# The second layer's W1 and W3 turned by VectorE and an exchange through DRAM, their residues formed by GpSimd

## The chip, the cores and the metric

The kernel runs on one core of one Trainium2 chip. The metric is the device time of one execution in microseconds (us), lower is better; of each kernel the median of several executions is given. A core has a matrix engine (TensorE, PE in the profile, with its weight loads as PEld), VectorE (DVE), ScalarE (ACT), GpSimd (POOL), and SyncE (SP), which in this kernel issues every DMA, in program order. The engines run side by side and wait for one another only through semaphores. SBUF is the on-chip memory of 128 partitions; PSUM holds what TensorE writes.

## The reference

The input `x` has 4 sequences of 512 rows with 256 features, all float32. Two blocks are applied one after the other, each of the form

```python
xn = layernorm(x)
x  = x + attn(xn) * silu(ffn(xn))
# ffn, the same in both blocks, with H = 1024, D = 256:
hidden = silu(xn @ W1.T) * (xn @ W3.T)      # W1, W3: (H, D)
out    = fwht(hidden) @ W2.T                # Walsh-Hadamard over H; W2: (D, H)
```

In block 0 `attn` is a recurrent form from a zero state, which comes down to one 256x256 matrix on `xn` and an RMS norm. In block 1 it is a causal attention of one head, after a second normalisation with gamma and beta. Each block has weights of its own.

## The kernel before

**Arithmetic.** TensorE multiplies reduced-precision numbers (fp32r). Each operand is therefore kept as two parts: `hi`, the rounded copy that ScalarE writes, and `lo`, the residue `value - hi`. A product is three matmuls, hi*hi, hi*lo and lo*hi (`mm3`, L329 to L331). `W1T`, `W3T` hold W1 and W3 transposed, both parts of each: the feature index on the partitions, the hidden index along the free dimension. Of the up product TensorE computes a chunk of 128 hidden units at a time for all 512 rows of a sequence, with 12 matmuls of 512 columns, 6 for each weight (`up_chunk`). The Walsh-Hadamard transform is folded into W2 beforehand: inside 128 by a matmul with a Hadamard matrix (`pair_hadamard`), across chunks by additions and subtractions on GpSimd (`butterfly`).

**Groups.** The work goes by sequences: groups 0 to 3 are block 0 of sequences 0 to 3, groups 4 to 7 block 1. In group n (1 to 3) TensorE runs, in this order: the eight down chunks of the group before into `O` (the gate), eight up chunks into the two halves of `GU`, and the recurrent matrix (`recurrent_mix`). `up_chunk` c waits for VectorE's product of chunk c-2, because it overwrites that half of `GU`; `recurrent_mix` waits for the product of chunk 6. Group 4 begins with six down chunks and then waits for `zt_ready`, the second-normalised rows turned and split in two parts, whose lo part GpSimd writes (L1172).

**The weights of the second block** come in during groups 1 to 3 as four pairs of chunks (pairs 4 to 7 in the code, `PAIRS + 0` to `PAIRS + 3`): `load_pair` fetches 256 rows of W1 and W3 and 256 columns of W2 into slot `i % 2` of `stage`. TensorE turns them in between the up chunks: `next_pair` (after up chunk 2 of each group, and for pair 6 after up chunk 4 of group 2) turns 4 blocks of 128x128 of W1 and 4 of W3 into the PSUM tile `T`; ScalarE writes their hi parts (`pair_hi`, L612) and VectorE their lo parts (`pair_lo`, L782). `next_pair_w2`, `next_hadamard`, `nat_hi`, `nat_lo` and `pair_u` do the same for W2, through `O`. The next load into a slot is issued by SyncE when TensorE has turned the pair in it (`w_tr`, `w2_tr`).

**The exchange that is there already.** The normalised rows of the next group and the gate are turned without TensorE: VectorE transposes 32x32 blocks into `GX` (`x_turn` L861 for rows, `gate_flip` L913 for the gate), SyncE writes `GX` to DRAM (`scatter`, L227, 512 KB in 1 KB pieces), waits until it has landed, and reads it back into `sT` with four DMAs of 128 KB, one per 32 partitions (`gather`, L232). `GX` and `sT` are each one buffer, used in turn by gate and rows. The rows in `sT` are then split by ScalarE (`x_hi`, L650) and VectorE (`x_lo`, L867).

**VectorE in an up chunk.** After the product of chunk c (`hf<-hf,GU`, L904) and the residue of the hidden values of chunk c-1 (L782) comes `between_chunks`: statistics of the next sequence at c = 1, the gate's product at c = 2, `nat_lo` and `pair_lo` at c = 3, `normalise` and `x_turn` at c = 4, `pair_u` (and in group 1 `nat_lo` of a second pair, in group 2 `pair_lo` of one) at c = 5, in group 1 another `pair_u` at c = 7. The order of work on every engine is the order written in the code.

Of the kernel before, what the change touches and what calls it, by code (L numbers as in the profile page):

```python
# [32 lines left out]
def two_block_kernel(nc, x_in, W_in, W_out, A_theta, B_real, B_imag, C_real, C_imag, norm_w,  # L33
# [27 lines left out]
    with ExitStack() as ctx:  # L61
# [97 lines left out]
        xT = [[XT[:, a, k, :] for k in range(KC)] for a in (0, 1)]  # L159
        def blocks_of(a, c0, c1):  # L160

            return ZP[:, a, c0 * P:c1 * P].rearrange("p (c q b) -> p c q b", q=QUADS, b=Q)
# [16 lines left out]
        c2_turned = sem("c2_turned")  # L179

# [31 lines left out]
        def _(sp):  # L212
# [45 lines left out]

            def spread_c2(m):

                sp.wait_ge(c2_turned, m + 1)
                sp.dma_start(c2_line, c2T[:, :]).then_inc(c2_out, 16)
                sp.wait_ge(c2_out, 16 * m + 16)
                sp.dma_start(c2B[:, :].rearrange("p (q r) -> p q r", q=QUADS),
                             c2_line.rearrange("(a q b) c -> a q (b c)", a=1, q=QUADS)[:, :, 0:P].broadcast_to([P, QUADS, P])).then_inc(c2_in, 16)
# [27 lines left out]
            for n in range(1, NB):  # L293
                move_gate(n - 1)
                if n < 3:
                    sp.wait_ge(w_tr, 2 * PAIRS + 2 * n)
                    sp.wait_ge(w2_tr, PAIRS + n)
                    load_pair(1, n + 1, stage[:, (n + 1) % 2, :, :], stage_loaded[(n + 1) % 2])
                if n == NB - 1:
                    spread_c2(0)  # L300
                move_rows(n + 1)
            move_gate(NB - 1)
# [23 lines left out]
        def _(pe):  # L326
# [41 lines left out]

            def next_pair(i):

                pe.wait_ge(w_lo, 2 * i)
                pair_transposes(i, stage[:, i % 2, :, :], stage_loaded[i % 2], 16 * (i // 2 + 1))
# [152 lines left out]
            def block0_group(n):  # L525
                pe.wait_ge(u_ready, PAIRS + (0, 2, 3)[n - 1])
                for i in range(HC):
                    down_chunk(0, n - 1, i)
                for c in range(HC):
                    up_chunk(0, n, c, False)  # L530
                    if c == 2:
                        pe.wait_ge(gateT_ready, 2 * n)
                        next_pair(PAIRS + (0, 1, 3)[n - 1])
                        next_pair_w2(PAIRS + (0, 2, 3)[n - 1])
                    if c == 4:
                        next_hadamard(PAIRS + (0, 2, 3)[n - 1])
                        if n == 1:
                            next_pair_w2(PAIRS + 1)
                        if n == 2:
                            next_pair(PAIRS + 2)  # L540
                    if c == 6 and n == 1:
                        next_hadamard(PAIRS + 1)
                recurrent_mix(n)

            def block1_group(n, prev_layer):
# [30 lines left out]
                if prev_layer == 0:  # L576
                    pe.wait_ge(w_lo, 4 * PAIRS)
# [31 lines left out]
        def _(act):  # L609
# [4 lines left out]
            def pair_hi(l, i, j, bank=T):  # L614

                for w, WT in enumerate((W1T[l], W3T[l])):
                    hi(WT[:, 0, :, bass.ds(2 * P * j, 2 * P)], bank[:, w, :].rearrange("p (k h) -> p k h", k=KC),
                       w_tr, 2 * i + w + 1, w_hi)

# [93 lines left out]
            def block0_group(n):  # L713
                act.wait_ge(hid_ready, 8 * n)
                squares(n - 1)
                x_hi(n)
                gate(n - 1)
                act.wait_ge(ssq_ready, 4 * n)
                for c in range(HC):
                    chunk(n, c, False)  # L720
                    if c == 3:
                        j = (0, 1, 3)[n - 1]
                        pair_hi(1, PAIRS + j, j)
                        nat_hi(PAIRS + (0, 2, 3)[n - 1], w2nat)
                    if c == 5 and n == 1:
                        nat_hi(PAIRS + 1, w2nat)
                    if c == 5 and n == 2:
                        pair_hi(1, PAIRS + 2, 2)
                hid_hi_chunk(n, HC - 1)
# [48 lines left out]
        def _(dve):  # L778
# [75 lines left out]

            def x_turn(n):

                dve.wait_ge(xn_ready, n + 1)
                if n > 1:
                    dve.wait_ge(gate_out, 16 * (n - 1))
                for k in range(KC):  # L860
                    dve.transpose(rows_gx[:, :, k, :].rearrange("p j (t b) -> p t j b", t=TILES),  # L861
                                  rows2[n % 2][:, :, k * P:(k + 1) * P].rearrange("p t (j a) -> p t j a", j=QUADS)).then_inc(rows_turned, 1)
# [61 lines left out]
            def between_chunks(n, c, last=False):  # L924
# [3 lines left out]
                if n < NB:  # L928
                    if c == 3:
                        nat_lo(PAIRS + (0, 2, 3)[n - 1], w2nat)  # L930
                        j = (0, 1, 3)[n - 1]
                        pair_lo(1, PAIRS + j, j)
                    if c == 5:
# [4 lines left out]
                        if n == 2:  # L938
                            pair_lo(1, PAIRS + 2, 2)
                    if c == 7 and n == 1:  # L940
                        pair_u(1, PAIRS + 1, 1)
                if c == (1 if n < NB else 0) and not last:
# [6 lines left out]
                if c == 4 and not last:  # L949
# [142 lines left out]
        def _(pool):  # L1092
# [42 lines left out]

            def rms_of(n):
# [22 lines left out]
            def block0_group(n):  # L1159
# [4 lines left out]
                add_to_x(n - 1, (n - 1) * TILES)  # L1164
                for j in ((0, 1), (2,), (3,))[n - 1]:
# [65 lines left out]
```

## Time and profile before

| what | value |
|---|---|
| time, median of 3 runs | 369.46 us (369.0 to 369.72) |
| the profiled execution | 369.02 us, span 367.2 us |
| PE busy | 359.4 us, 98% of the span |
| DVE busy | 247.4 us, 67% |
| ACT busy | 164.3 us, 45% |
| POOL busy | 88.5 us, 24% |
| DMA | 34.12 MB by the DMA queue, 93 GB/s over the span to and from HBM |
| TensorE clock granted | full in all 40 slices |

The span runs from the first to the last recorded instruction of the profiled execution; what is beyond it up to the measured time (369.02 - 367.2 = 1.8 us) lies before and after. Busy is the time in which an engine has an instruction in it. A matmul row gives a duration (0.39 us for 512 columns) that is longer than the distance to the next start (0.23 us), because matmuls are pipelined; distances between starts are what TensorE's time is made of.

### The profile page before, as it was taken

How to read it: one execution, taken by the hardware profiler on the slowest of the kernel's cores; microseconds unless marked ns; L12 is line 12 of the kernel's file. 1: busy time of each engine (PE TensorE's matmuls, PEld its weight loads, DVE VectorE, ACT ScalarE, POOL GpSimd, SP SyncE). 2: the span in 40 equal slices, each digit the busy share in tenths (PEclk: the TensorE clock that was granted, in tenths of full speed). 3: DMA queues.
4: the chain of work that ended last, by engine and by line, in shares of the span. 5: the costliest groups of instructions: out<-in, count | busy, mean ns of one | idle time of the engine just before them, and what ended most of it. 6: DMA issues, size and time to landing. Idle time of an engine off the chain costs nothing.

```text
span 367.2 us, 5050 instructions
## 1 busy us (share of the span) xinstructions
PE 359.4 (98%) x1849; PEld 305.6 (83%) x1849; DVE 247.4 (67%) x479; ACT 164.3 (45%) x319; POOL 88.5 (24%) x112
## 2 busy tenths in 40 slices
PE   6999999999999999999999999999999999999996
PEld 3788888887888888888888888888888888888895
DVE  4679955696459843886648994588735887356542
ACT  2645371254144523546274664545435364353601
POOL 1142710133105110724807020060300603004002
PEclk9999999999999999999999999999999999999999
DMA  7996210323032302021043410533305334054001
GB/s 234 281 317 196 75 42 0 119 83 114 2 114 87 116 0 88 28 89 59 27 156 77 115 30 2 186 73 106 97 3 185 72 89 114 2 173 113 30 1 57
DMA packets 37920, 34.43 MB, mean 94 GB/s; under 512 B 5380, under 2 KB 37384, under 8 KB 37896
## 3 DMA queue, kind: packets, MB, share of 16 engines
q1 hardware_dynamic: 37896, 34.12, 30.8%
q8 instruction: 14, 0.23, 0.3%
q14 instruction: 10, 0.08, 0.1%
HBM read 21.99 MB, written 12.12 MB: 93 GB/s over the span
## 4 chain that ended last, share of the span: by engine, by line
PE 89%; DVE 7%; DMA 1%; issue 1%; SPq 0%; ACT 0%; DVEq 0%
PE GU L329 18%; PE GU L331 18%; PE GU L330 18%; PE O L329 8%; PE O L330 8%; PE O L331 8%; PE T L336 1%; DVE hid L782 1%; DVE hf L904 1%; DVE rows L922 1%; DMA stage<-in_L_ffn_W 1%; PE O L405 1%; PE T L329 1%; PE T L331 1%; PE T L330 1%; PE O L336 1%
## 5 line engine op out<-in xcount | busy, mean ns | idle before, releaser
L669 ACT ACTIVATE hf<-GU 128x512 f32<-128x512 f32 x64 | 38.2, 599 | 87.5 <-DVE hid L782 53.5
L904 DVE TENSOR_TENSOR hf<-hf,GU 128x512 f32<-128x512 f32 x64 | 43.6, 681 | 37.0 <-PE GU L331 31.4
L329 PE MATMUL GU<-XT,W1T 128*128 128x512 f32 x128 | 51.0, 398 | 0.7 <-DVE XT L782 0.7
L331 PE MATMUL GU<-XT,W1T 128*128 128x512 f32 x128 | 50.0, 391 | 0.0
L330 PE MATMUL GU<-XT,W1T 128*128 128x512 f32 x128 | 49.9, 390 | 0.0
L329 PE MATMUL GU<-XT,W3T 128*128 128x512 f32 x128 | 49.9, 390 | 0.0
L331 PE MATMUL GU<-XT,W3T 128*128 128x512 f32 x128 | 49.8, 389 | 0.0
L330 PE MATMUL GU<-XT,W3T 128*128 128x512 f32 x128 | 49.8, 389 | 0.0
L782 DVE TENSOR_TENSOR hid<-hf,hid 128x512 fp32r<-128x512 f32 x64 | 48.1, 752 | 0.5
L329 PE MATMUL O<-hid,W2hi 128*128 128x512 f32 x112 | 44.0, 393 | 0.0
L330 PE MATMUL O<-hid,W2hi 128*128 128x512 f32 x112 | 43.7, 390 | 0.0
L331 PE MATMUL O<-hid,W2lo 128*128 128x512 f32 x112 | 43.6, 389 | 0.0
L612 ACT ACTIVATE hid<-hf 128x512 fp32r<-128x512 f32 x64 | 40.0, 624 | 6.4 <-DVE hf L904 6.4
L1146 POOL TENSOR_TENSOR X<-X,rows 128x256 f32<-128x256 f32 x28 | 23.8, 880 | 22.5 <-DVE rows L922 22.5
L329 PEld LDWEIGHTS GU<-XT,W1T 128*128 128x128 f32 x128 | 24.0, 188 | 5.7 <-DVE XT L782 0.9
L331 PEld LDWEIGHTS GU<-XT,W1T 128*128 128x128 f32 x128 | 24.0, 188 | 5.2
L330 PEld LDWEIGHTS GU<-XT,W3T 128*128 128x128 f32 x128 | 24.0, 188 | 5.1
L331 PEld LDWEIGHTS GU<-XT,W3T 128*128 128x128 f32 x128 | 24.0, 188 | 5.1
L1117 POOL TENSOR_TENSOR vtmp<-varb,ln_eps 128x4 f32<-128x4 f32 x8 | 1.6, 204 | 110.4 <-DVE varb L842 110.4
L329 PEld LDWEIGHTS GU<-XT,W3T 128*128 128x128 f32 x128 | 24.0, 188 | 5.1
L330 PEld LDWEIGHTS GU<-XT,W1T 128*128 128x128 f32 x128 | 24.1, 188 | 4.4
L329 PEld LDWEIGHTS O<-hid,W2hi 128*128 128x128 f32 x112 | 21.0, 188 | 4.9 <-DVE hid L782 0.3
(182 smaller groups left out, 719.2 us busy)
## 6 DMA issues: line engine op xcount, KB each, us to landing
stage<-in_L_ffn_W SPq DMA_DIRECT2D x24, 256.0 KB, 5.5
swap_rows<-GX SPq DMA_DIRECT2D x7, 512.0 KB, 3.7
sT<-swap_rows SPq DMA_DIRECT2D x28, 128.0 KB, 2.7
swap_gate<-GX SPq DMA_DIRECT2D x7, 512.0 KB, 2.9
sT<-swap_gate SPq DMA_DIRECT2D x28, 128.0 KB, 2.6
swap_p<-PX SPq DMA_DIRECT2D x4, 640.0 KB, 3.2
PL<-swap_p SPq DMA_DIRECT2D x16, 160.0 KB, 3.2
X<-in_L_attn_x SPq DMA_DIRECT2D x1, 1536.0 KB, 9.8
```

The lines of the kernel that those rows point to most:

```text
L329: pe.matmul(o, lhs(0), rhs(0), start=start, stop=False)
L330: pe.matmul(o, lhs(0), rhs(1), start=False, stop=False)
L331: return pe.matmul(o, lhs(1), rhs(0), start=False, stop=stop)
L336: last = pe.transpose(bank[:, b * P:(b + 1) * P], src, ident[:, :])
L405: last = pe.matmul(O[:, 0, k * D:(k + 1) * D], win[:, m, k * P:(k + 1) * P], woutT[:, m, :], start=(m == 0), stop=(m == MC - 1))
L612: act.activation(dst, src, ACT.Copy).then_inc(done, 1)
L669: act.activation(hf[:, c % 2, :], GU[:, c % 2, 0, :], ACT.Silu).then_inc(silu_done, 1)
L782: dve.tensor_tensor(dst, src, hi_part.bitcast(F32), ALU.subtract).then_inc(done, 1)
L904: dve.tensor_tensor(hf[:, c % 2, :], hf[:, c % 2, :], GU[:, c % 2, 1, :], ALU.mult).then_inc(mul_done, 1)
L922: dve.tensor_tensor(st, st, turned[:, :, t, :, :].rearrange("p j k a -> p k j a"), ALU.mult).then_inc(prod_ready, 1)
L1117: pool.tensor_tensor(vtmp[:, :], varb[:, :], ln_eps[:, :], ALU.add).then_inc(rstd_step, 1)
L1146: pool.tensor_tensor(xt, xt, rows2[n % 2][:, t, :], ALU.add).then_inc(combined, 1)
```

## The change

Three things are changed, for groups 1 to 3 alone.

1. W1 and W3 of pairs 4 to 7 are no longer turned by TensorE. VectorE transposes their 32x32 blocks from `stage` into `GX` (`w_turn`), SyncE exchanges them through a new DRAM tensor `swap_w` (`move_w`) back into the same slot of `stage`, ScalarE writes the hi parts from there in four instructions of 256 columns (`landed_hi`), and GpSimd the lo parts, also in four (`landed_lo`).
2. The places in the order of work shift: `w_turn` comes after chunk 1 (pair 6: after chunk 3 of group 2), `landed_hi` after chunk 5 (pair 6: chunk 7), the statistics move from chunk 1 to chunk 0, `x_turn` from chunk 4 to chunk 5, and on GpSimd `landed_lo` stands between `add_to_x` and `pair_butterfly`.
3. On SyncE `move_w` stands between the gate's and the rows' exchange; the load of pairs 6 and 7 is issued behind `move_rows` and waits for `w1_lo`, the lo parts of the pair that had the slot. Layer 1 waits for `w1_lo` where it waited for `w_lo`.

```diff
@@ -157,6 +157,20 @@
         xT = [[XT[:, a, k, :] for k in range(KC)] for a in (0, 1)]
+        def slot_of(i):
+            return stage[:, i % 2, 0:2, :].rearrange("p w f -> p (w f)").rearrange("p (q f) -> p q f", q=QUADS)
+        def w_landed(i, w, k):
+            half = slot_of(i).rearrange("p q (w a k b) -> p q w a k b", w=2, a=2, k=KC)
+            return half[:, :, w, :, k, :].rearrange("p q a b -> p a q b")
+        def w_part(a, i, w, k):
+            j = i - PAIRS
+            return (W1T, W3T)[w][1][:, a, k, 2 * P * j:2 * P * (j + 1)].rearrange("p (a q b) -> p a q b", a=2, q=QUADS)
@@ -177,6 +191,8 @@
         c2_turned = sem("c2_turned")
+        w_turned, w_out, w_moved, w1_hi, w1_lo = sem("w_turned"), sem("w_out"), sem("w_moved"), sem("w1_hi"), sem("w1_lo")
+        swap_w = nc.dram_tensor("swap_w", [QUADS, P, 4 * 2 * Q], F32).ap()
@@ -255,6 +271,16 @@
+            def move_w(i):
+                sp.wait_ge(w_turned, 2 * (i - PAIRS) + 2)
+                if i > PAIRS:
+                    sp.wait_ge(w_moved, 64 * (i - PAIRS))
+                scatter(swap_w, w_out)
+                sp.wait_ge(w_out, 16 * (i - PAIRS) + 16)
+                for j in range(QUADS):
+                    sp.dma_start(slot_of(i)[j * Q:(j + 1) * Q], swap_w[j].rearrange("(q b) f -> b q f", q=QUADS)).then_inc(w_moved, 16)
@@ -292,13 +318,15 @@
                 move_gate(n - 1)
-                if n < 3:
-                    sp.wait_ge(w_tr, 2 * PAIRS + 2 * n)
-                    sp.wait_ge(w2_tr, PAIRS + n)
-                    load_pair(1, n + 1, stage[:, (n + 1) % 2, :, :], stage_loaded[(n + 1) % 2])
+                for j in ((0,), (1, 2), (3,))[n - 1]:
+                    move_w(PAIRS + j)
                 if n == NB - 1:
                     spread_c2(0)
                 move_rows(n + 1)
+                if n < 3:
+                    sp.wait_ge(w1_lo, 2 * KC * n)
+                    sp.wait_ge(w2_tr, PAIRS + n)
+                    load_pair(1, n + 1, stage[:, (n + 1) % 2, :, :], stage_loaded[(n + 1) % 2])
             move_gate(NB - 1)
@@ -365,11 +393,6 @@
-            def next_pair(i):
-                pe.wait_ge(w_lo, 2 * i)
-                pair_transposes(i, stage[:, i % 2, :, :], stage_loaded[i % 2], 16 * (i // 2 + 1))
@@ -530,14 +553,11 @@
                         pe.wait_ge(gateT_ready, 2 * n)
-                        next_pair(PAIRS + (0, 1, 3)[n - 1])
                         next_pair_w2(PAIRS + (0, 2, 3)[n - 1])
...
                         if n == 1:
                             next_pair_w2(PAIRS + 1)
-                        if n == 2:
-                            next_pair(PAIRS + 2)
                     if c == 6 and n == 1:
@@ -574,7 +594,7 @@
                 if prev_layer == 0:
-                    pe.wait_ge(w_lo, 4 * PAIRS)
+                    pe.wait_ge(w1_lo, 2 * KC * PAIRS)
                 for c in range(HC):
@@ -616,6 +636,13 @@
+            def landed_hi(i):
+                act.wait_ge(w_moved, 64 * (i - PAIRS) + 64)
+                for w in (0, 1):
+                    for k in range(KC):
+                        act.activation(w_part(0, i, w, k), w_landed(i, w, k), ACT.Copy).then_inc(w1_hi, 1)
@@ -719,13 +746,13 @@
                     if c == 3:
-                        j = (0, 1, 3)[n - 1]
-                        pair_hi(1, PAIRS + j, j)
                         nat_hi(PAIRS + (0, 2, 3)[n - 1], w2nat)
                     if c == 5 and n == 1:
                         nat_hi(PAIRS + 1, w2nat)
-                    if c == 5 and n == 2:
-                        pair_hi(1, PAIRS + 2, 2)
+                    if c == 5:
+                        landed_hi(PAIRS + (0, 1, 3)[n - 1])
+                    if c == 7 and n == 2:
+                        landed_hi(PAIRS + 2)
                 hid_hi_chunk(n, HC - 1)
@@ -852,11 +879,25 @@
+            def w_turn(i, n):
+                for w in (0, 1):
+                    dve.wait_ge(stage_loaded[i % 2][w], 16 * (i // 2 + 1))
+                dve.wait_ge(gate_out, 16 * n)
+                if i > PAIRS:
+                    dve.wait_ge(w_out, 16 * (i - PAIRS))
+                gx = GX[:, :, :, :, :].rearrange("p j t k a -> p j (t k a)").rearrange("p j (w c b) -> p j w c b", w=2, b=Q)
+                for w in (0, 1):
+                    dve.transpose(gx[:, :, w, :, :].rearrange("p j c b -> p c j b"),
+                                  stage[:, i % 2, w, :].rearrange("p (c j a) -> p c j a", j=QUADS, a=Q)).then_inc(w_turned, 1)
...
                     dve.wait_ge(gate_out, 16 * (n - 1))
+                if 1 < n <= NB:
+                    dve.wait_ge(w_out, 16 * (1, 3, 4)[n - 2])
                 for k in range(KC):
@@ -926,27 +967,27 @@
                 if n < NB:
+                    if c == 1:
+                        w_turn(PAIRS + (0, 1, 3)[n - 1], n)
                     if c == 3:
                         nat_lo(PAIRS + (0, 2, 3)[n - 1], w2nat)
-                        j = (0, 1, 3)[n - 1]
-                        pair_lo(1, PAIRS + j, j)
+                        if n == 2:
+                            w_turn(PAIRS + 2, n)
                     if c == 5:
...
                         if n == 1:
                             nat_lo(PAIRS + 1, w2nat)
-                        if n == 2:
-                            pair_lo(1, PAIRS + 2, 2)
                     if c == 7 and n == 1:
                         pair_u(1, PAIRS + 1, 1)
-                if c == (1 if n < NB else 0) and not last:
+                if c == 0 and not last:
                     stats(n + 1, ((n + 1) % NB) * TILES)
...
                     normalise(n + 1, ((n + 1) % NB) * TILES)
-                if c == 4 and not last:
+                if c == (5 if n < NB else 4) and not last:
                     x_turn(n + 1)
@@ -1133,6 +1174,13 @@
+            def landed_lo(i):
+                for w in (0, 1):
+                    for k in range(KC):
+                        pool.wait_ge(w1_hi, 2 * KC * (i - PAIRS) + KC * w + k + 1)
+                        pool.tensor_tensor(w_part(1, i, w, k), w_landed(i, w, k), w_part(0, i, w, k).bitcast(F32), ALU.subtract).then_inc(w1_lo, 1)
@@ -1162,6 +1210,8 @@
                 add_to_x(n - 1, (n - 1) * TILES)
+                for j in ((0,), (1, 2), (3,))[n - 1]:
+                    landed_lo(PAIRS + j)
                 for j in ((0, 1), (2,), (3,))[n - 1]:
```

## Rows read from the trace of the kernel before

**Rows 1.** The page: busy time by engine, and the chain that ended last.
```profile
PE 359.4 (98%) x1849; PEld 305.6 (83%) x1849; DVE 247.4 (67%) x479; ACT 164.3 (45%) x319; POOL 88.5 (24%) x112
...
PE 89%; DVE 7%; DMA 1%; issue 1%; SPq 0%; ACT 0%; DVEq 0%
```

**Rows 2.** TensorE's waits, whole run: us in total, times, longest.
```profile
PE O L355 <- DVE w2nat L782: 0.6, 1, 0.6
```

**Rows 3.** TensorE in order of time: start, us, engine, line, operation [idle before].
```profile
70.69 1.03 PE L336 MATMUL T<-ident,stage 128*128 128x128 f32 x8
71.56 0.60 PE L336 MATMUL O<-ident,stage 128*128 128x128 f32 x4
71.91 0.48 PE L329 MATMUL GU<-XT,W1T 128*128 128x512 f32 x1
...
83.41 0.39 PE L330 MATMUL GU<-XT,W3T 128*128 128x512 f32 x1
83.64 0.39 PE L331 MATMUL GU<-XT,W3T 128*128 128x512 f32 x1
84.61 0.47 PE L355 MATMUL O<-w2nat,hadmR 128*128 128x512 f32 x1 [0.59 <-DVE w2nat L782]
...
116.83 0.39 PE L356 MATMUL O<-w2nat,hadmR 128*128 128x512 f32 x1
117.29 1.09 PE L336 MATMUL T<-ident,stage 128*128 128x128 f32 x8
118.14 0.48 PE L329 MATMUL GU<-XT,W1T 128*128 128x512 f32 x1
...
174.78 0.39 PE L329 MATMUL GU<-ZT,AR 128*128 128x512 f32 x1
```

**Rows 4.** Groups of instructions from 57 to 167 us: busy, mean ns, idle before.
```profile
L336 PE MATMUL T<-ident,stage 128*128 128x128 f32 x32 | 4.2, 274 | 0.1
...
L782 DVE TENSOR_TENSOR W1T<-T,W1T 128x512 fp32r<-128x512 f32 x4 | 2.7, 678 | 0.0
```

**Rows 5.** VectorE in order of time.
```profile
80.79 1.31 DVE L861 STREAM_TRANSPOSE GX<-rows 128x512 f32<-128x512 f32 x2
82.02 0.65 DVE L904 TENSOR_TENSOR hf<-hf,GU 128x512 f32<-128x512 f32 x1
...
83.79 0.68 DVE L782 TENSOR_TENSOR w2nat<-O,w2nat 128x512 fp32r<-128x512 f32 x1
...
84.98 0.94 DVE L782 TENSOR_TENSOR hid<-hf,hid 128x512 fp32r<-128x512 f32 x1
...
158.47 1.31 DVE L861 STREAM_TRANSPOSE GX<-rows 128x512 f32<-128x512 f32 x2
```

**Rows 6.** ScalarE in order of time.
```profile
169.07 1.15 ACT L650 ACTIVATE XT<-sT 128x512 fp32r<-128x512 f32 x2 [1.37 <-DMA sT<-swap_rows]
```

**Rows 7.** Busy time by stretch, PE, PEld, DVE, ACT, POOL: group 2's up chunks.
```profile
101.60:126.40 24.80, 24.72 (x119) 20.42 (x119) 19.90 (x40) 11.33 (x22) 6.50 (x8) 1.00 0.34 107
```

**Rows 8.** GpSimd in order of time.
```profile
84.63 0.74 POOL L1099 TENSOR_TENSOR U<-U 128x256 f32<-128x256 f32 x1
...
171.67 2.66 POOL L1172 TENSOR_TENSOR ZT<-zfull,ZT 128x512 fp32r<-128x512 f32 x2 [2.60 <-ACT ZT L612]
```

**Rows 9.** Line 867 on VectorE: shortest, median and longest in ns.
```profile
L867 DVE TENSOR_TENSOR XT<-sT,XT x14: 684/1287/1777, 58.0 to 311.0; 128x512 fp32r<-128x512 f32 x14
```

**Rows 10.** SyncE's queue in order of time: DMA issues.
```profile
82.12 0.37 SPq L227 DMA_DIRECT2D swap_rows<-GX  x1
85.07 1.75 SPq L232 DMA_DIRECT2D sT<-swap_rows  x4
...
158.64 0.38 SPq L264 DMA_DIRECT2D c2B<-c_line  x1
159.80 0.36 SPq L227 DMA_DIRECT2D swap_rows<-GX  x1
164.82 1.74 SPq L232 DMA_DIRECT2D sT<-swap_rows  x4
```

## The prediction

> **What bounds the kernel now.** I read the page's busy shares first. TensorE is busy for 98% of the span and makes up 89% of the chain that ended last, VectorE 7%; DMA, ScalarE and GpSimd hardly appear [rows 1]. So time falls only where TensorE has fewer instructions or waits less. Then TensorE's waits: behind the first microseconds there is one in the whole run, 0.6 us for VectorE's `w2nat` residue in group 1 [rows 2]. Then TensorE in order of time at each place that the diff touches [rows 3]: starts of 512-column matmuls are 0.23 us apart, and the batches of weight transposes stand between two up chunks with nothing beside them, so they lie on the path in full. Since TensorE is full from there to the end, what is taken from it in groups 1 to 3 should reach the end unchanged, unless something that is now just early becomes late. The reader should look for the margins of those things.
>
> **What goes from TensorE.** 32 transposes of 128x128 in four batches of 8 [rows 4]. A batch in front of the W2 transposes costs the distance between the two starts, 71.56 - 70.69 = 0.87 us [rows 3]; there are three, one in each group, 2.61 us. The slow first matmul behind a batch (0.32 instead of 0.23) stays there, because the four W2 transposes stay. The fourth batch, in group 2 after chunk 4, stands alone: the matmul before it starts at 116.83 and would let the next start at 117.06; it starts at 118.14, so 1.08 us. Together 3.69 us.
>
> **What the reordering does to the one wait.** In group 1 the last matmul of chunk 6 starts at 83.64, the next could at 83.87 and starts at 84.61: 0.74 us lost to `nat_lo` of pair 5, which VectorE starts at 83.79 [rows 3, 5]. VectorE was late because `x_turn` (80.79 to 82.02) stood ahead of chunk 5's product [rows 5]. Now `x_turn` comes behind `nat_lo`, and chunk 5's product can start when TensorE has chunk 5: it ended it at 83.87 - 12 x 0.227 = 81.14, now 0.87 earlier, 80.27, product from 80.54. From that product to `nat_lo` it was 83.79 - 82.02 = 1.77 us, so `nat_lo` starts at 82.31, ends at 82.99, and TensorE goes on at 83.13 (it was 84.61 - 84.47 = 0.14 behind the end); it could at 83.0. The wait shrinks from 0.74 to 0.13: 0.61 us gained. Bounds: 0 (the wait stays) to 0.74.
>
> **What is added, and what hides it.**
> - ScalarE: four instructions of 256 columns for two of 512. 512 columns from SBUF take 0.58 us [rows 6], so one of 256 lies between 0.29 (half) and 0.58 (all fixed); near half, because VectorE's and ScalarE's rows are nearly proportional to columns: about 1.4 us a pair where 1.2 was. ScalarE is busy 11.3 of 24.8 us in group 2's chunks [rows 7]; nothing on TensorE's path at either end, since `hid_hi` of the chunk stands ahead of it.
> - VectorE: per pair two 512-column transposes from SBUF, 1.31 us as `x_turn`'s [rows 5], for two residues of 0.68 (0.6 start to start) [rows 4]: +0.1 us. But the place moves from chunk 3 to chunk 1, where the statistics leave for chunk 0. VectorE is busy 19.9 of 24.8 us in group 2 [rows 7], and that stretch shrinks to 22.85. Walked through with 0.6 us starts and the distances above, the nearest thing is chunk 6's product in group 2, some 1.1 us ahead of the recurrent matrix; no stall by itself.
> - GpSimd: 16 subtractions of 256 columns, 0.74 us each like the butterfly's [rows 8], 3.0 us a pair. Nothing waits for them but the next load of the slot and layer 1, 15 us later. They do disturb VectorE: the residue at 84.98, which reads two SBUF tiles, took 0.94 us beside the butterfly of 84.63, against 0.68 [rows 4, 5, 8], and `x_lo` varies from 0.68 to 1.78 [rows 9]. One or two such VectorE instructions meet each pair's 3 us; 0.26 to 1.1 us each, against the 1.1 us of margin. I put 0.3 us on TensorE for all four pairs; ends 0 and 1.5.
> - SyncE, for each pair: one scatter and four gathers of the sizes that are there, and a wait for `w_turned` and for the scatter's landing (2.95 us, then 1.75 of issuing) [rows 10] and some 2.7 to land. Pair 4: turned by 70.7, back by about 78, while ScalarE asks for it at 81. Queued behind it are the rows' exchange (turned at 84.3, when the queue is free) and the load of pair 6, which goes out at about 89 instead of 72 and is wanted at 109; even at 7.5 us (1.5 times the 5.0 of the slowest 512 KB) it is there. Group 2 has two exchanges in a row: pair 6 is turned at about 117 and is back at 124; ScalarE reaches it 1.2 us early, and behind it waits `hid_hi` of chunk 7, wanted at 129.9. Rows of group 3 leave at 122.7, land at 130, are wanted at 138 less 2.5.
> - In group 3 the rows are the tight ones. TensorE enters block 1's first product at 174.78, without a wait [rows 3]; GpSimd's part of its operand ends at 171.67 + 2.66 = 174.33 [rows 8]: a margin of 0.45 us. The chain back: ScalarE takes the rows from DMA at 169.07 [rows 6], gathers from 164.82, scatter at 159.80 [rows 10], `x_turn` ends there [rows 5]. Chunk 5 ended at 158.3 (174.78 less 36 down matmuls, 8.2, 24 half-length ones, 2.9, and two chunks, 5.4), now at 157.4. Behind it come product, residue and `pair_u`, so `x_turn` runs from 159.5 to 160.8, 1.0 us later than now, while TensorE is 0.87 earlier. Against this, the scatter took 5.0 us because the broadcast of `c2B` had gone out 1.2 us ahead; in group 1 it took 2.95 [rows 10]. The broadcast keeps its place in chunk 4 and is now over 3 us ahead. I take 3.6 us: gathers at 164.4 to 164.5, 0.3 earlier than now, operand at 174.0, TensorE there at 173.9: 0.1 us of wait. Bounds: 0 (2.95 us) and 1.5 (5.0 us).
>
> **The sum.** 3.69 + 0.61 - 0.3 - 0.1 = 3.9 us off the profiled execution of 369.02 us, 365.1 us. The median of the three runs is 0.44 above that execution and the runs spread over 0.7; I forecast 365.3 us.
>
> [...] The rows show VectorE slowed beside GpSimd by 0.26 us in one instruction and up to 1.1 in another [rows 4, 5, 9]. [...] The rows also show eight blocks turned by TensorE in 0.87 us, by VectorE in 1.31 plus an exchange of some 7 us. [...]
>
> **Rivals.**
> 1. *GpSimd's residues hold VectorE (slower).* Place: the products behind `landed_lo` in groups 1 and 2. If each of the 16 reaches TensorE with 0.74 us: 11.8 - 4.3 = 7.5 over, 376.5 us; with half of them, 370.6. It decides for slower from 4.3 / 16 = 0.27 us each. For: [rows 5, 9], VectorE at 80% [rows 7]. Against: only residues and the gate's product have two SBUF inputs, about a third of VectorE's work, and TensorE runs two chunks ahead of a late product. 9%.
> 2. *Group 4's rows come late.* VectorE another 0.5 to 1 us behind at `x_turn`, scatter at 5.0 us: TensorE waits about 2 us for `zt_ready`, 367.1 us. For: a margin of 0.45 us. Against: SyncE's queue is empty then. 14%.
> 3. *VectorE binds inside groups 1 and 2.* A `w_turn` of 1.31 us goes to TensorE once or twice: 366.4 to 367.7 us. For: [rows 7]. Against: the work is only moved. 10%.
> 4. *No gain*: TensorE only waits elsewhere, 3.9 us given back in groups 1 to 3, 369.0 us. 5%.
>
> The forecast itself has 62%. Faster means by over 0.2% (0.74 us, about what a measurement of this kernel tells from no change): forecast and rivals 2 and 3, 86%; within 0.2% 5%; slower 9%. The range runs from 364.3 (all 3.69 + 0.74 = 4.43 us won, 364.6, and 0.3 for the measurement) to 367.6 (rivals 2 and 3); outside are rival 1, most of 4, and a few per cent beyond each end.
>
> **What would show it.** Right: 32 fewer TensorE instructions, up chunk 3 starting 1.2 - 0.87 us behind chunk 2's end in each group, group 2's chunks in 22.9 us instead of 24.8, the `w2nat` wait at most 0.2 us, a wait for `ZT` under 0.3 us, everything after group 4's start equal and 3.9 us earlier. Wrong: TensorE waits for `hf` (L904) in groups 1 to 3, a wait for `ZT`, `XT` or the lo parts of W1 and W3, or VectorE residues of 1 us and more beside `landed_lo` with a late product behind them.

## The result, and the profile after

The changed kernel takes 365.78 us (median of 6 runs, 365.44 to 366.35) against 369.34 us of the kernel before in the same series (6 runs, 368.82 to 370.79): a ratio of 0.9901, 95% interval 0.9889 to 0.9914, 3.6 us (1%) faster, well clear of the noise. The profiled execution took 365.77 us with a span of 364.0 us. The forecast was 365.3, range 364.3 to 367.6.

The page first, busy shares and the chain by engine. TensorE has 32 instructions fewer and stays at 98%; GpSimd rose from 24 to 28% [rows 1].

```profile
PE 356.7 (98%) x1817; PEld 302.2 (83%) x1817; DVE 250.2 (69%) x479; ACT 165.6 (45%) x327; POOL 102.0 (28%) x128
...
PE 96%; DMA 1%; DVE 1%; SPq 1%; issue 0%; ACT 0%; DVEq 0%
```

TensorE's waits over the run (us in total, times, longest). The wait for pair 5's `w2nat` is still there, as long as before [rows 2]:

```profile
PE O L383 <- DVE w2nat L809: 0.6, 1, 0.6
```

TensorE in order of time, at the places of [rows 3]. The batches of eight transposes are gone: chunk 3 begins 0.35 us behind chunk 2 instead of 1.22, and in group 2 chunk 5 follows the Hadamard pair at once (115.58, 115.81). Two things were not in the forecast: the gap from 83.19 to 84.17, and 0.26 us from 76.73 to 76.99 with a slow first matmul (0.30) behind it. The last two rows answer to 174.78: block 1's first product starts without a wait.

```profile
71.04 0.60 PE L364 MATMUL O<-ident,stage 128*128 128x128 f32 x4
71.39 0.48 PE L357 MATMUL GU<-XT,W1T 128*128 128x512 f32 x1
...
76.73 0.39 PE L359 MATMUL GU<-XT,W3T 128*128 128x512 f32 x1
76.99 0.47 PE L383 MATMUL O<-w2nat,hadmR 128*128 128x512 f32 x1
77.29 0.40 PE L384 MATMUL O<-w2nat,hadmR 128*128 128x512 f32 x1
...
83.19 0.39 PE L359 MATMUL GU<-XT,W3T 128*128 128x512 f32 x1
84.17 0.47 PE L383 MATMUL O<-w2nat,hadmR 128*128 128x512 f32 x1 [0.58 <-DVE w2nat L809]
...
115.58 0.40 PE L384 MATMUL O<-w2nat,hadmR 128*128 128x512 f32 x1
115.81 0.39 PE L357 MATMUL GU<-XT,W1T 128*128 128x512 f32 x1
...
171.34 0.40 PE L359 MATMUL O<-hid,W2lo 128*128 128x512 f32 x1
171.57 0.39 PE L357 MATMUL GU<-ZT,AR 128*128 128x512 f32 x1
```

In the kernel before, the matmul that now starts at 76.99 had its `w2nat` in time. VectorE, then TensorE:

```profile
76.39 0.68 DVE L782 TENSOR_TENSOR w2nat<-O,w2nat 128x512 fp32r<-128x512 f32 x1
```

```profile
77.48 0.39 PE L355 MATMUL O<-w2nat,hadmR 128*128 128x512 f32 x1
```

TensorE's time from the first up matmul of group 1 to block 1's first product is the measure used below, since the part ahead of it varies from run to run. Each entry is the distance between two starts in the trace of one profiled execution.

| kernel | group 1 | group 2 | group 3 | together |
|---|---|---|---|---|
| before | 39.12 | 38.54 | 34.60 | 112.26 |
| changed | 38.28 | 36.56 | 33.85 | 108.69 |
| changed, second profile | 38.32 | 36.56 | 34.05 | 108.93 |

So 3.57 us are gone, 0.84, 1.98 and 0.75 by group, as many as the medians differ by (3.56). From block 1's first product to the end of the span it is 192.42 us before and 192.43 after. The two profiled executions differ by only 3.25 us, because group 1 began at 62.88 in this one and at 62.52 before. That 0.36 us was lost ahead of the run's first up matmul (12.36 against 11.98), where nothing is changed: the granted TensorE clock stood at 0.89, 0.50 and 0.76 in the stretches 7 to 9, 9 to 11 and 11 to 13 us, and at 1.00 in the profile before.

VectorE, GpSimd, ScalarE and SyncE in order of time, to be read beside [rows 5, 6, 8, 10]. `x_turn` stands behind `nat_lo` as planned, but the residue at 81.58 takes 1.24 us, with GpSimd's first added subtraction starting 0.05 us ahead of it.

```profile
80.97 0.69 DVE L945 TENSOR_TENSOR hf<-hf,GU 128x512 f32<-128x512 f32 x1 [1.16 <-PE GU L359]
81.58 1.24 DVE L809 TENSOR_TENSOR hid<-hf,hid 128x512 fp32r<-128x512 f32 x1
82.74 0.68 DVE L824 TENSOR_SCALAR U<-O 128x512 f32<-128x512 f32 x1
83.34 0.68 DVE L809 TENSOR_TENSOR w2nat<-O,w2nat 128x512 fp32r<-128x512 f32 x1
...
157.26 1.29 DVE L902 STREAM_TRANSPOSE GX<-rows 128x512 f32<-128x512 f32 x2
```

```profile
81.53 1.89 POOL L1182 TENSOR_TENSOR W1T<-stage,W1T 128x256 fp32r<-128x256 f32 x2 [4.68 <-ACT W1T L645]
83.37 1.42 POOL L1182 TENSOR_TENSOR W3T<-stage,W3T 128x256 fp32r<-128x256 f32 x2
...
168.75 2.67 POOL L1222 TENSOR_TENSOR ZT<-zfull,ZT 128x512 fp32r<-128x512 f32 x2 [2.87 <-ACT ZT L632]
```

```profile
166.15 1.15 ACT L677 ACTIVATE XT<-sT 128x512 fp32r<-128x512 f32 x2 [1.65 <-DMA sT<-swap_rows]
```

```profile
155.87 0.38 SPq L290 DMA_DIRECT2D c2B<-c_line  x1
158.58 0.36 SPq L243 DMA_DIRECT2D swap_rows<-GX  x1
161.77 1.74 SPq L248 DMA_DIRECT2D sT<-swap_rows  x4
```

Group 2's up chunks (busy PE, PEld, DVE, ACT, POOL) took 24.80 us [rows 7] and take 22.84; VectorE is busy 20.15 of them:

```profile
101.16:124.00 22.84, 22.84 (x104) 18.73 (x103) 20.15 (x40) 10.32 (x22) 8.34 (x10) 1.00 0.50 150
```

And the added instructions from 57 to 167 us (busy, mean ns, idle before): GpSimd's two reads 0.88 us on average instead of the 0.74 assumed, ScalarE's 0.41 a quarter.

```profile
L1182 POOL TENSOR_TENSOR W1T<-stage,W1T 128x256 fp32r<-128x256 f32 x8 | 7.5, 962 | 15.0 <-ACT W1T L645 15.0
L1182 POOL TENSOR_TENSOR W3T<-stage,W3T 128x256 fp32r<-128x256 f32 x8 | 6.2, 792 | 0.0
L891 DVE STREAM_TRANSPOSE GX<-stage 128x512 f32<-128x512 f32 x8 | 5.2, 684 | 0.0
L645 ACT ACTIVATE W1T<-stage 128x256 fp32r<-128x256 f32 x8 | 2.9, 410 | 0.0
```

### The profile page after: what moved, and what is told of

Read it like the earlier page. It is cut to its first block, busy times and chain, and to the rows that moved or that the text cites. A ratio compares the mean times of both kernels' runs of the same rounds, so it can differ in the third digit from the quotient of the medians.

```text
span 364.0 us, 5036 instructions
## 1 busy us (share of the span) xinstructions
PE 356.7 (98%) x1817; PEld 302.2 (83%) x1817; DVE 250.2 (69%) x479; ACT 165.6 (45%) x327; POOL 102.0 (28%) x128
## 3 DMA queue, kind: packets, MB, share of 16 engines
q1 hardware_dynamic: 42312, 38.32, 34.8%
## 4 chain that ended last, share of the span: by engine, by line
PE 96%; DMA 1%; DVE 1%; SPq 1%; issue 0%; ACT 0%; DVEq 0%
PE GU L357 20%; PE GU L359 20%; PE GU L358 20%; PE O L357 8%; PE O L358 8%; PE O L359 8%; DMA stage<-in_L_ffn_W 1%; PE T L364 1%; PE O L364 1%; PE O L428 1%; PE T L357 1%; PE T L359 1%; PE T L358 1%; PE O L501 1%; PE O L500 1%; PE O L499 1%
## 5 line engine op out<-in xcount | busy, mean ns | idle before, releaser
L809 DVE TENSOR_TENSOR hid<-hf,hid 128x512 fp32r<-128x512 f32 x64 | 49.6, 774 | 1.2 <-ACT hid L632 0.8
L1222 POOL TENSOR_TENSOR ZT<-zfull,ZT 128x512 fp32r<-128x512 f32 x8 | 11.4, 1420 | 52.2 <-ACT ZT L632 51.9
```

The source lines that it names most:

```text
L809: dve.tensor_tensor(dst, src, hi_part.bitcast(F32), ALU.subtract).then_inc(done, 1)
L1222: pool.tensor_tensor(zT[1][k], zfull[:, k, :], zT[0][k].bitcast(F32), ALU.subtract).then_inc(zt_ready, 1)
```

## The experiments

My theory from this profile: the gain is TensorE's transposes and nothing else; the 0.6 us of the `w2nat` wait did not come because GpSimd's first subtraction holds VectorE's residue; the exchange is hidden. The rivals stand in the expectations. All ratios are against the kernel before in the same series.

**TensorE's transposes put back.**

```diff
                     if c == 2:
                         pe.wait_ge(gateT_ready, 2 * n)
+                        for w in (0, 1):
+                            transposes(T[:, w, :], [ident[:, :]] * 4)
...
+                        if n == 2:          # at c == 4
+                            for w in (0, 1):
+                                transposes(T[:, w, :], [ident[:, :]] * 4)
```

> The changed kernel with TensorE's 32 transposes put back at their old places (of a constant tile, into the same bank, read by nobody), everything else as changed. If the gain is TensorE's transposes alone, they cost 3.69 us plus the slow tail behind a batch, about 3.8: 369.5 us, and the three Hadamard waits behind chunk 4 (0.03 us and a slow matmul each) go. If a good part of the gain came from the new order of work or from elsewhere, it stays under 368.5 us.

369.14 us, ratio 0.9993 (0.9979 to 1.0007): the whole gain is gone. The stretch by group is 39.33, 38.24, 34.73, together 112.30 us, 3.61 more than the changed kernel and 0.04 from the kernel before. All else that the change does, exchange, order and GpSimd's work, comes to about nothing on TensorE in sum; by group it is 0.21 us more, 0.30 less (the wait in front of the fourth batch is gone, as the point-by-point account below says) and 0.13 more than in the kernel before. The waits in front of the Hadamard matmul behind chunk 4 went in groups 2 and 3 (0.23 us between starts), as expected, and not in group 1 (77.58 to 77.98): there the residue of VectorE that stands ahead of `nat_lo` took 1.27 us, beside GpSimd's additions to X. VectorE, then GpSimd:

```profile
75.96 1.27 DVE L814 TENSOR_TENSOR hid<-hf,hid 128x512 fp32r<-128x512 f32 x1
77.16 0.68 DVE L814 TENSOR_TENSOR w2nat<-O,w2nat 128x512 fp32r<-128x512 f32 x1
```

```profile
73.38 3.31 POOL L1199 TENSOR_TENSOR X<-X,rows 128x256 f32<-128x256 f32 x4 [3.55 <-DVE rows L968]
```

Block 1's first product waits 0.11 us in this trace:

```profile
174.81 0.39 PE L359 MATMUL O<-hid,W2lo 128*128 128x512 f32 x1
175.15 0.49 PE L357 MATMUL GU<-ZT,AR 128*128 128x512 f32 x1
```

**The new order alone, on the kernel before.**

```diff
-                if c == (1 if n < NB else 0) and not last:
+                if c == 0 and not last:
                     stats(n + 1, ((n + 1) % NB) * TILES)
...
-                if c == 4 and not last:
+                if c == (5 if n < NB else 4) and not last:
                     x_turn(n + 1)
```

> The kernel before with only the two moves of VectorE's work in groups 1 to 3: statistics at chunk 0, turning of the rows at chunk 5. Theory: this alone takes x_turn out of the way of pair 5's w2nat residue, with no GpSimd residue beside it: the 0.74 us stall shrinks to about 0.1, 368.7 us, against 369.3 before. Rival: the stall comes from the pair's own place in the order, and nothing changes (369.3), or x_turn later in group 3 makes TensorE wait for ZT and it gets slower (369.8).

369.19 us, ratio 0.9994 (0.9985 to 1.0003): no change that can be told. By group 38.56, 38.74, 34.75. Group 1 gains 0.56 us: without a GpSimd reader beside it the residue takes 0.68 us, and the wait for `w2nat` is out of the list.

```profile
82.54 0.68 DVE L782 TENSOR_TENSOR hid<-hf,hid 128x512 fp32r<-128x512 f32 x1
```

Groups 2 and 3 give 0.35 back. In group 3 block 1's first product waits 0.15 us for its rows (0.38 between two starts), since `x_turn` is later here too: the rival's wait is real, though small. In group 2 TensorE's fourth batch waits for the lo part of the batch before:

```profile
PE T L336 <- DVE W3T L782: 0.3, 1, 0.3
```

The mechanism of the forecast (`x_turn` out of the way, a shorter wait) is thus right where it stands alone. The total is neither the 368.7 of the theory nor anything that the time can tell from it.

**Group 1's parts one chunk later.**

```diff
-                    if c == 5:
+                    if c == (6 if n == 1 else 5):
                         landed_hi(PAIRS + (0, 1, 3)[n - 1])
```

> The changed kernel with ScalarE's hi parts of group 1, and so GpSimd's lo parts, after chunk 6 instead of chunk 5. Theory: GpSimd's first W1 residue (start 81.53) held VectorE's hidden residue of 81.58 for 0.56 us, which kept the 0.74 us wait for w2nat; with the residue later, that instruction takes 0.68 again, the wait falls to about 0.15 us and the time by 0.6, to 365.2 us. Rival (the wait is set by something else, the chunk 5 product or ScalarE): 365.8, wait unchanged.

365.29 us, ratio 0.9886 (0.9869 to 0.9902). The median fell by 0.5, which the interval alone wouldn't settle; the trace does. Group 1 takes 37.75 us, 0.53 less than in the changed kernel. VectorE and TensorE in order of time:

```profile
80.68 0.69 DVE L945 TENSOR_TENSOR hf<-hf,GU 128x512 f32<-128x512 f32 x1 [1.16 <-PE GU L359]
81.28 0.68 DVE L809 TENSOR_TENSOR hid<-hf,hid 128x512 fp32r<-128x512 f32 x1
...
82.49 0.68 DVE L809 TENSOR_TENSOR w2nat<-O,w2nat 128x512 fp32r<-128x512 f32 x1
```

```profile
82.90 0.39 PE L359 MATMUL GU<-XT,W3T 128*128 128x512 f32 x1
83.31 0.47 PE L383 MATMUL O<-w2nat,hadmR 128*128 128x512 f32 x1
```

From the product of chunk 5 to `nat_lo` it is 1.81 us, against 2.37 with GpSimd beside it (80.97 to 83.34) and 1.77 in the forecast. TensorE's gap is 0.41 instead of 0.98.

**GpSimd writes zeros and reads nothing.**

```diff
-pool.tensor_tensor(w_part(1, i, w, k), w_landed(i, w, k), w_part(0, i, w, k).bitcast(F32), ALU.subtract)
+pool.memset(w_part(1, i, w, k).bitcast(F32), 0.0)
```

> The changed kernel with GpSimd writing zeros as the lo parts of the second block's W1 and W3 instead of subtracting (this part of the computation is left out): 16 instructions that read nothing. Theory (two readers of SBUF exclude each other): VectorE's hidden residues beside them keep 0.68 us, the w2nat wait falls to 0.15 us, time 365.2 us. Rival (any GpSimd instruction holds VectorE, or writes count): residues of 0.9 to 1.2 us stay, 365.8 us.

364.87 us, ratio 0.9881 (0.9863 to 0.9900), group 1 in 37.76 us. Here GpSimd's instructions lie beside the residue as in the changed kernel, the first 0.06 us ahead of it, and it takes 0.68 us. VectorE, then GpSimd:

```profile
80.62 0.68 DVE L809 TENSOR_TENSOR hid<-hf,hid 128x512 fp32r<-128x512 f32 x1
```

```profile
80.56 0.62 POOL L1182 MEMSET W1T<- 128x256 f32 x2 [4.67 <-ACT W1T L645]
```

So it is GpSimd's reading of SBUF that holds VectorE's residue here, not its being busy: the residue took 1.24 us beside the subtraction and 0.68 beside the memset. The zeros are also shorter (0.31 us against 0.88), so a pair lies beside VectorE for 1.2 us instead of 3.3; for the one residue that matters the start is the same.

**Lo parts by VectorE.**

```diff
-                for j in ((0,), (1, 2), (3,))[n - 1]:      # GpSimd
-                    landed_lo(PAIRS + j)
+                    if c == 6:                             # VectorE, between_chunks
+                        landed_lo(PAIRS + (0, 1, 3)[n - 1])
+                    if c == 7 and n == 2:
+                        landed_lo(PAIRS + 2)
```

> The changed kernel with the lo parts formed by VectorE (four instructions of 256 columns a pair, about 1.5 us, after chunk 6, pair 6's after chunk 7) instead of GpSimd. Theory: no GpSimd reader is left beside the residue of chunk 4, so the w2nat wait of group 1 falls by 0.55 us; the place after chunk 6 has room on VectorE, so the time is that of the run with group 1 later, 365.2 us. Rival (VectorE at 88% of group 2's chunks has no room): product or residue of chunk 7 late, TensorE waits 1 us or more at the down chunks, 366.3 us or more.

365.43 us, ratio 0.9882 (0.9866 to 0.9897); by group 37.77, 36.95, 33.83, together 108.55. VectorE had the room: a pair takes it 1.34 us in group 2 (121.68 to 123.02), and the product of chunk 7 starts 0.59 us behind the last matmul of its chunk, against 0.50 in the changed kernel.

```profile
121.68 0.75 DVE L887 TENSOR_TENSOR W1T<-stage,W1T 128x256 fp32r<-128x256 f32 x2
122.35 0.76 DVE L887 TENSOR_TENSOR W3T<-stage,W3T 128x256 fp32r<-128x256 f32 x2
123.02 0.68 DVE L952 TENSOR_TENSOR hf<-hf,GU 128x512 f32<-128x512 f32 x1
```

"Residues formed by GpSimd" is not what makes the kernel faster: VectorE does them in 1.3 us a pair where GpSimd takes 3.3 and holds VectorE on the way. In group 2 this trace lost 0.39 us, nearly all of it in front of the Hadamard matmul behind chunk 4. The delay is there already at VectorE's product of chunk 2, 8.80 us behind the group's start against 8.44 in the changed kernel. Group 2's added instructions lie behind that place, and what held the product isn't shown.

**No transposes on VectorE, no exchange.** `w_turn` and `move_w` are left out; ScalarE waits for the load itself:

```diff
-                act.wait_ge(w_moved, 64 * (i - PAIRS) + 64)
+                for w in (0, 1):
+                    act.wait_ge(stage_loaded[i % 2][w], 16 * (i // 2 + 1))
```

> The changed kernel without VectorE's eight transposes and without the exchange through DRAM; ScalarE and GpSimd split what was loaded as it is (the turning is left out). Theory: both are hidden in full, and GpSimd still holds the residue of chunk 4 in group 1: 365.6 us, within 0.2 of the changed kernel. Rival (the exchange or the added transposes cost TensorE time through VectorE or the DMA queue): 365.0 us or less, the Hadamard waits behind chunk 4 gone.

365.98 us, ratio 0.9897 (0.9879 to 0.9914); by group 38.33, 36.57, 33.90, together 108.80, 0.11 from the changed kernel. Eight transposes of 0.68 us on VectorE and 20 DMA issues cost TensorE nothing that can be told, and the waits in front of the Hadamard matmuls stayed as in the changed kernel (about 0.25 us between starts). The residue is held here too:

```profile
81.36 1.23 DVE L808 TENSOR_TENSOR hid<-hf,hid 128x512 fp32r<-128x512 f32 x1
```

**Every subtraction on GpSimd twice.**

```diff
+                        pool.tensor_tensor(..., ALU.subtract).then_inc(lo_once, 1)
+                        pool.wait_ge(lo_once, 2 * KC * (i - PAIRS) + KC * w + k + 1)
                         pool.tensor_tensor(..., ALU.subtract).then_inc(w1_lo, 1)
```

> The changed kernel with every lo subtraction on GpSimd done twice, one behind the other: 6.6 us a pair instead of 3.3. Theory: little on VectorE's residues (0 to 0.3 us more in group 1), but group 2's two pairs now run to about 132 us, so the RMS factor (ready at 131.3 now) comes 3.5 us later, VectorE's scaling and x_lo behind it end about 1.3 us after TensorE wants group 3's rows: 367.0 us. Rival (each added GpSimd subtraction holds VectorE for its length and reaches TensorE): 16 x 0.74 = 11.8 us more, 377 us.

368.26 us where 367.0 was expected, ratio 0.9966 (0.9949 to 0.9984), by the ratios 2.4 us over the changed kernel; the stretch is 110.88 us, 2.19 more, and group 1 has none of it (38.31). What comes is one wait in front of group 3's first chunk. TensorE's waits, then GpSimd's last step of the RMS factor and VectorE's scaling behind it:

```profile
PE GU L358 <- DVE XT L909: 1.8, 1, 1.8
```

```profile
133.43 1.02 POOL L1191 TENSOR_TENSOR rms<-rtmp,mhalf 128x4 f32<-128x4 f32 x1
```

```profile
134.49 1.67 DVE L1001 SCALAR_TENSOR_TENSOR GU<-GU,rms,normB 128x256 f32<-128x256 f32 x4 [7.83 <-POOL rms L1191]
```

The place is the expected one, the size larger (1.8 against 1.3): the factor came 4.1 us later in its group instead of the 3.5 I had put. In the changed kernel the factor was ready at 131.3 and `x_lo` ended at 135.5, 2.2 us ahead of group 3's start at 137.72: that is GpSimd's margin in group 2. The rival's 11.8 us are out.

**A version with these places spread.**

```diff
-                    if c == 5:                      # ScalarE
+                    if c == (5 if n == 2 else 6):
                         landed_hi(PAIRS + (0, 1, 3)[n - 1])
-                    if c == 4:                      # TensorE
+                    if c == (4 if n == 1 else 5):
                         next_hadamard(PAIRS + (0, 2, 3)[n - 1])
-                    if c == 5:                      # VectorE
+                    if c == (5 if n == 1 else 6):
                         pair_u(1, PAIRS + j, j)
```

> A version meant to beat both: the changed kernel with the hi and lo parts after chunk 6 in groups 1 and 3, and in groups 2 and 3 the Hadamard matmul after chunk 5 and pair_u after chunk 6. Theory: 0.55 us from the w2nat wait of group 1, 0.1 each from the Hadamard waits behind chunk 4 of groups 2 and 3, and pair_u out of the way of group 3's rows: 364.9 us, 0.7 to 0.9 below the changed kernel. Rival (the waits only move): as the run with group 1 later, 365.2 us.

365.08 us, ratio 0.9866 (0.9852 to 0.9881); by group 37.78, 36.44, 33.73, together 107.95, 0.74 less than the changed kernel, 0.27 less than with group 1 later. It was run once more beside the changed kernel:

> The changed kernel once more, on one chip with the spread version: 3.5 to 3.6 us under the kernel before, as its first runs and its trace say (3.57).

> The spread version (as e8_spread) beside the changed kernel. Its trace has 0.74 us less on TensorE from group 1 to block 1's first product, so 0.7 us below the changed kernel, 4.3 below the kernel before. If the difference of the traces is chance, the two agree within 0.2.

Changed again: 365.46 us, ratio 0.9889 (0.9874 to 0.9903), so 4.2 us under the kernel before by the medians, 0.6 more than expected; the 3.6 of the first series lies at the edge of the interval. Spread again: 365.34 us, ratio 0.9882 (0.9866 to 0.9899). In the traces the difference holds: 108.93 against 107.92 us (37.75, 36.44, 33.73, each within 0.03 of the first profile). In the medians of this series it is 0.12 us and within the intervals. The spread version has less work on the path by its traces and beats the kernel before clearly; that it beats the changed kernel in measured time isn't shown. Its profiled executions began group 1 at 62.76 and 64.10 us, the changed kernel's at 62.88 and 61.87: a part of the run that none of these kernels touches varies by over 2 us. The traces say where. Of the 2.23 us between 61.87 and 64.10, 2.20 are there at the first up matmul (11.39 and 13.59): the first weights came 0.78 us later, and the transposes of the rows took 1.71 us from start to start instead of 0.88, the batch behind them 1.62 where the other profile has 1.03 and a wait of 0.70. Spread again:

```profile
7.68 1.94 PE L364 MATMUL GU<-ident,stage 128*128 128x128 f32 x8 [2.45 <-DMA stage<-in_L_ffn_W]
...
10.26 1.91 PE L364 MATMUL GU<-ident,rows 128*128 128x128 f32 x8
11.97 1.86 PE L364 MATMUL T<-ident,stage 128*128 128x128 f32 x8
13.59 0.50 PE L357 MATMUL GU<-XT,W1T 128*128 128x512 f32 x1
```

## Why the prediction was right, point by point

- **Transposes off TensorE, 3.69 us.** Right in size: 3.61 us when put back. One part was named wrongly. Of the 1.08 us of the fourth batch 0.79 is the batch (117.60 to 118.39 with the transposes back); most of the rest, 0.23 us, was a wait in front of it (116.83 to 117.29), which the change removes too. And one part was left out: the chunk behind a batch takes 2.85 us instead of 2.72. In front of chunk 3 that stays, but behind the fourth batch it went (2.86 to 2.72), 0.14 us more.
- **The `w2nat` wait, 0.61 us gained.** This step failed, though the total came out inside the range. The order of VectorE's work did what was said, as the order alone (0.56 us) and group 1 later (0.53 us) show, but the forecast booked GpSimd's disturbance elsewhere: I had put all 16 subtractions at 0.3 us and looked at the products behind them. The one instruction that they meet on the path is the residue of chunk 4, 0.05 us behind the first subtraction, held for 0.56 us and standing ahead of the very `nat_lo` whose lateness was to shrink. The wait stayed at 0.98 - 0.23 = 0.75 us.
- **GpSimd beside VectorE, -0.3 us, else no stall.** In groups 2 and 3 residues beside it were held too (0.99, 1.00 and 0.76 us at 119.41, 126.37 and 155.98) and nothing reached TensorE. A single hold was put at 0.26 to 1.1 us; these four took 0.08 to 0.56 (0.76 to 1.24 less the 0.68 of a residue alone). The price was 0.56 us, all in group 1, and it cancelled the gain above. "Nothing waits for them but the next load of the slot and layer 1" overlooked what stands behind them in GpSimd's own order: the RMS factor, with 2.2 us to spare, as the doubled subtractions show.
- **A margin that was not in the forecast.** The Hadamard matmul behind chunk 4 had `w2nat` in time before, by 0.27, 0.42 and 0.34 us in groups 1 to 3 (77.48 against 76.39 + 0.68 and the 0.14 that lie between the end of a residue and the matmul behind it). With TensorE 0.87 us earlier, `nat_lo` (76.16 + 0.68 = 76.84) lets it go at 76.99 instead of 76.96: 0.03 us and a slow matmul of 0.08, 0.1 in each of three groups. In the spread version, where this matmul comes a chunk later in groups 2 and 3, both are gone there.
- **Group 4's rows, 0.1 us.** Nearly right: `x_turn` was to end 1.0 us later, counted from the start of group 3, and ended 1.2 us later; the scatter was to take 3.6 us and took 3.19 (158.58 to 161.77), the broadcast 2.7 us ahead. No wait in the first profile, 0.2 us in the second (0.43 between two starts), 0 to 0.15 in the other runs. The margin of 0.45 us is used up: GpSimd's part ends at 171.42, 0.15 ahead of the matmul.
- **ScalarE, SyncE, the exchange, VectorE's transposes: nothing.** Shown by the run without them. ScalarE's quarters took 0.41 us by their rows and 0.31 from start to start (81.03 to 81.65 for two).
- **Sum.** By the starts of TensorE's instructions: 3.69 for the batches and the wait in front of the fourth, 0.14 for the chunk behind it, -0.32 for the three Hadamard matmuls, 0 for `w2nat`, 0 for group 4's rows, and 0.06 of small differences: 3.57 instead of 3.9. The time is 0.48 above the forecast. That it is so near is in part luck: a gain of 0.6 us did not come, and the 0.4 us set aside for GpSimd and for group 4's rows, which were not spent where they were expected, covered most of it.
- **Rivals.** Rival 1, GpSimd's residues on TensorE's path, is real at one place (0.56 us), not at 16. Rival 2 did not come, its margin is gone. Rival 3 is refuted by group 2, whose chunks took 22.84 us where 22.85 was forecast, and again by VectorE doing the residues as well. Rival 4 is refuted.
- **Left open.** Why the version with VectorE's residues had a later product of chunk 2 in group 2. What makes the first transposes slow in some executions. And whether the spread version is faster: of its four executions in the last series three have a mean granted clock of 0.995 or less and the fourth is the slow start shown above, while of the changed kernel's four one has 0.995 and three 1.00, so the two medians don't compare the same starts.

## What to carry to other kernels

On a kernel whose bound engine has no idle time, work moved off it can pay its distance between starts nearly in full, even where it takes longer elsewhere (here 3.57 us for 3.69 taken off). What is lost is lost at the things that were just in time, so find them first: here the Hadamard matmul's operand was 0.27 to 0.42 us early in three groups and group 4's rows 0.45, less than the 0.87 us by which TensorE came earlier. A helper engine should not be placed beside the feeding engine just because both are free on average: look which of their instructions read the same memory at the one moment that counts, and shift it by a chunk (here the residue went from 1.24 us to 0.68, and group 1 took 0.53 us less).

## What the runs showed of the hardware

- VectorE's residue of 512 float32 columns with both inputs in SBUF took 0.67 us at 122.71 in the changed kernel, with no GpSimd instruction beside it, and 1.24 at 81.58, where a GpSimd subtraction of 256 columns had started 0.05 us ahead of it. GpSimd was held too: its second subtraction, at 82.22, took 1.20 us, against 0.74 for the first. Beside GpSimd's memset, started 0.06 us ahead, such a residue took 0.68. The closer behind the subtraction's start the residue began, the longer it took: 0.05 us behind 1.24, 0.28 behind 1.00 (126.09 and 126.37), 0.30 behind 0.99 (119.11 and 119.41), 0.53 behind 0.76 (155.45 and 155.98). These four ended 1.28 or 1.29 us behind the subtraction's start.
- Instructions with one input in PSUM kept their length beside GpSimd's SBUF reads in the changed kernel: `U<-O` at 82.74 and `w2nat<-O,w2nat` at 83.34 took 0.68 us each, `hf<-hf,GU` at 85.16 took 0.64; with GpSimd idle they took 0.68 (83.19, kernel before), 0.68 (77.16, transposes back) and 0.65 (82.02, kernel before). So did VectorE's transposes: 1.29 us for two at 83.94, beside GpSimd, 1.31 for two at 80.79 in the kernel before, with GpSimd idle.
- With the transposes back, a residue beside GpSimd's additions to X (SBUF tiles too) took 1.27 us, and the four additions 3.31. In the changed kernel, where the additions began at 73.01, they took 3.83 us, 1.24 of it the last one, which began at 75.60, and the residue that had begun at 75.56 kept 0.68.
- A GpSimd subtraction of 256 columns took 0.73 us at its shortest in the changed kernel and 0.88 on average over the 16; VectorE, where it did them, took 0.34 from start to start.
- The granted TensorE clock was 0.50 between 9 and 11 us in four of the twelve profiles (changed, transposes back, order alone, spread) and 1.00 in the other eight. TensorE had waited 1.66 us for the first weights just before in the changed kernel's first profile, with the drop, and 1.67 in its second, without, so these profiles don't show what sets it off. In six profiles the eight transposes of the rows took 1.70 or 1.71 us from start to start instead of 0.87 to 0.94 (1.39 in the run without the exchange): these four, and two (group 1 later, spread again) whose granted clock is recorded as 1.00 there.
- Of the 42 executions of the kernel before that were run beside the experiments, 14 have a mean granted clock of 0.993 to 0.995; they took 0.3 us longer on average than the other 28 (369.72 against 369.42).
